# Reordering the steps of a software-pipelined graph layer on TensorE, VectorE and ScalarE

## The edit

Four things are changed, all in the first layer's lists of stages:

- VectorE: `one_hots` goes from lag 1 to lag 2, `add_early` from near the end of the step to its front, and `ordered_norm0` from behind `add_sums` to ahead of it.
- TensorE: `early_sums` goes from behind `message_sums` to ahead of it, and `message_sums` gets one wait more, on the one-hots of its own pair.
- ScalarE: the two Silus of a pair become two stages, and `keep_early` stands between them; `std0` goes to the end.
- Nothing is added to or taken from the computation; the number of instructions on each engine stays as it is, and no stage that issues a DMA is moved.

```diff
-            def messages(k, m, q):
-                u = m % 2
-                for h in range(2):
+            def messages(h):
+                def body(k, m, q):
                     g = 2 * k + h
...
-                  of_pair(1, edge_features), of_pair(0, window_x), of_pair(2, messages),
-                  of_unit(9, lambda j: None if rsqrt_on_pool(j) else std0(j)), of_early(2, keep_early))
+                  of_pair(1, edge_features), of_pair(0, window_x), of_pair(2, messages(0)),
+                  of_early(2, keep_early), of_pair(2, messages(1)),
+                  of_unit(9, lambda j: None if rsqrt_on_pool(j) else std0(j)))
...
             def message_sums(k, m, q):
                 u = m % 2
 
+                pe.wait_ge(oh_made, done(k))
                 pe.wait_ge(sums_added, done(k - 2))
...
-                  of_early(3, early_kept), of_pair(1, turn_ef), of_pair(2, pre_sums), of_early(2, early_rows), (0, NPAIR, keys_taken),
+                  of_early(3, early_kept), of_pair(1, turn_ef), of_pair(2, pre_sums), of_early(2, early_rows),
+                  of_early(3, early_sums), (0, NPAIR, keys_taken),
                   of_unit_in(FIRST_BEFORE, UNITS - 1, 9, hnew_read), of_pair(3, message_sums),
-                  at_steps({4: weight_products}), of_early(3, early_sums),
+                  at_steps({4: weight_products}),
...
-                  of_pair(1, windows), of_pair(1, one_hots(0, sums_ps, oh_made)),
-                  of_pair(2, add_gathered), of_pair(3, add_sums), of_unit(9, ordered_norm0), (0, NPAIR, sort_edges),
-                  of_early(4, add_early), of_early(1, early_hots))
+                  of_early(4, add_early), of_pair(1, windows), of_pair(2, one_hots(0, sums_ps, oh_made)),
+                  of_pair(2, add_gathered), of_unit(9, ordered_norm0), of_pair(3, add_sums), (0, NPAIR, sort_edges),
+                  of_early(1, early_hots))
```

More of the change, by code:

```diff
@@ L1018, in messages @@
                     act.wait_ge(sums_ps, done(k - 2))
-                    a.activation(msg[:, 2 * u + h, :], bank[0][:, :] if h == 0 else gath[:, 2 * m + 1, :], ACT.Silu).then_inc(msg_made, 1)
+                    a.activation(msg[:, 2 * (m % 2) + h, :], bank[0][:, :] if h == 0 else gath[:, 2 * m + 1, :],
+                                 ACT.Silu).then_inc(msg_made, 1)
+                return body
             def hidden0(j, run=0):
```

## The program it belongs to

```
messages = silu(concat(h[src], h[dst], edge_feat) @ W1 + b1) @ W2 + b2
agg      = segment_sum(messages, dst)
h1       = silu(concat(h, agg) @ W3 + b3) @ W4 + b4 + h;   x1 = layernorm(x + h1)

z   = (1 + eps) * x1 + segment_sum(x1[src], dst)
out = layernorm(x1 + relu(layernorm(relu(z @ V1 + c1) @ V2 + c2 + x1)))
```

## Baseline

| what | value |
|---|---|
| median of 3 runs | 1585.11 us (1584.65 to 1585.91) |
| profiled execution, own time | 1584.71 us |
| its span, first to last instruction | 1582.5 us |
| TensorE, VectorE, ScalarE, GpSimd busy | 80%, 68%, 40%, 70% of the span |
| mean granted TensorE clock | 0.896 |

### Its profile

The page is one execution under the profiler, slowest core; times in us unless marked ns, Lnnn a source line. Parts: engine busy times, 40 slices in busy tenths (PEclk is TensorE's granted clock), DMA queues, the critical chain, the costliest instruction groups (busy, mean ns, idle before and its releaser), DMA issues.

```text
span 1582.5 us, 30869 instructions
## 1 busy us (share of the span) xinstructions
PE 1260.8 (80%) x7897; PEld 1067.1 (67%) x7897; DVE 1076.0 (68%) x2404; ACT 635.8 (40%) x1257; POOL 1103.1 (70%) x1164
## 2 busy tenths in 40 slices
PE   6577777777777877778776777778799999999993
PEld 5455656566656765656665666667599999999882
DVE  5688888778656655556555655556657778878766
ACT  3644555555546445445444454446111111111111
POOL 1777777777777777776666666667577777777771
PEclk9788888888888988898889898889799999999996
DMA  5433333333345444444434444432588877778731
GB/s 192 114 89 84 93 92 92 92 94 92 93 81 137 124 116 120 115 128 107 104 104 118 110 114 108 107 100 79 168 257 236 235 229 228 229 224 236 217 109 46
DMA packets 189123, 214.13 MB, mean 135 GB/s; under 512 B 60426, under 2 KB 149517, under 8 KB 189011
## 3 DMA queue, kind: packets, MB, share of 16 engines
q1 hardware_dynamic: 138399, 131.62, 27.7%
q0 software_dynamic: 36352, 74.52, 19.5%
q10 hardware_dynamic: 14260, 6.68, 1.5%
HBM read 202.74 MB, written 9.85 MB: 134 GB/s over the span
## 4 chain that ended last, share of the span: by engine, by line
PE 47%; POOL 17%; issue 13%; DVE 8%; DVEq 5%; ACT 5%; DMA 3%; ACTq 1%; SPq 1%; POOLq 0%
POOL gath L870 17%; PE bank L1409 10%; PE bank L1385 9%; PE bank L1225 6%; PE bank L1211 6%; PE bank L1337 4%; DVEq L1902 4%; PE bank L1215 3%; PE bank L1358 3%; DVE gath L1898 2%; PE bank L1371 2%; ACT L1030 2%; DMA gath<-src_term,src_col 1%; PE bank L1227 1%; PE bank L1197 1%
## 5 line engine op out<-in xcount | busy, mean ns | idle before, releaser
L870 POOL DMA_INDIRECT gath<-src_term,src_col x784 | 751.2, 958 | 300.6 <-issue 222.0
L870 POOL DMA_INDIRECT gath<-layer_input,src_col x336 | 328.2, 977 | 105.9 <-issue 100.6
L1211 PEld LDWEIGHTS bank<-terms_r,terms_l 128*128 128x128 f32 x1568 | 244.8, 230 | 101.0 <-issue 95.9
L1622 DVE TENSOR_TENSOR oh<-bank,dst_rel 128x1024 f32<-128x1024 f32 x140 | 170.7, 1219 | 174.5 <-PE bank L1227 173.9
L1211 PE MATMUL bank<-terms_r,terms_l 128*128 128x128 f32 x1568 | 252.9, 314 | 33.1 <-DVE terms_l L1889 21.8
L1019 ACT ACTIVATE msg<-gath 128x512 f32<-128x512 f32 x98 | 61.7, 629 | 428.7 <-DVE gath L1898 379.7
L1889 DVE TENSOR_SCALAR_CACHE_REDUCE terms_l<-dst_bc,node_col 64x512 f32<-64x512 int32 x196 | 221.7, 1131 | 12.2 <-issue 6.4
L1225 PE MATMUL bank<-oh,msg 128*128 128x128 f32 x1568 | 202.9, 285 | 2.7 <-DVE dst_rows_f L1739 1.5
L1225 PEld LDWEIGHTS bank<-oh,msg 128*128 128x128 f32 x1568 | 196.0, 203 | 3.7 <-DVE dst_rows_f L1739 1.7
L1215 PE MATMUL bank<-gath,ident 128*128 128x512 f32 x196 | 131.8, 761 | 63.4 <-DMA gath<-src_term,src_col 63.4
L1409 PE MATMUL bank<-S 128*128 128x288 f32 x672 | 169.9, 406 | 0.0
(11 more groups left out here) (210 smaller groups left out, 1923.5 us busy)
## 6 DMA issues: line engine op xcount, KB each, us to landing
dst_bc<-in_dst SPq DMA_DIRECT2D x195, 128.0 KB
xT<-sorted_src SPq DMA_DIRECT2D x42, 512.0 KB
xs<-layer_input SPq DMA_DIRECT2D x136, 128.0 KB
gath<-src_term,src_col POOLq DMA_INDIRECT x784
terms_l<-layer_input SPq DMA_DIRECT2D x88, 128.0 KB
terms_r<-layer_input SPq DMA_DIRECT2D x88, 128.0 KB
msg<-layer_input SPq DMA_DIRECT2D x80, 128.0 KB
ef_s<-in_edge_attr SPq DMA_DIRECT2D x97, 64.0 KB
```

The source lines that it names most:

```text
L870: g.indirect_dma_start(out=gath[:, slot, j * D:(j + 1) * D], out_offset=None, in_=table[0:rows, :], in_offset=bass.IndirectOffsetOnAxis(ap ...
L1211: last = mm(bank[h][:, j * D:(j + 1) * D], terms_l[:, u, h, j, :], terms_r[:, u, h, j, :], start=j == 0 or h == 1, stop=h == 1)
L1622: ve_.tensor_tensor(oh[:, u, :, :], iota_ps.unsqueeze(1).to_broadcast(shape), dst_rel[:, ds((k + first) * (2 * CH), 2 * CH)].unsqueeze(2). ...
```

## On the chip

Faster: a run takes 4.2% less time than it did.

| | before | after |
|---|---|---|
| time, median | 1585.19 us | 1519.73 us |
| lowest to highest | 1583.96 to 1587.64, 8 runs | 1517.42 to 1520.6, 8 runs |
| profiled execution: own time, span | 1584.7, 1582.5 us | 1517.8, 1515.6 us |
| first gather of the second layer | 1086.51 | 1030.14 |
| the second layer's first one-hots | 1121.53 | 1054.43 |

The ratio is 0.9584 (95% interval 0.9573 to 0.9594): 4.2% faster. In every trace of this study, those of the experiments too, the second layer takes 459.7 to 461.8 us.

What follows compares the result with a forecast made beforehand. A loop through TensorE, VectorE and ScalarE bound the early stage, gathers the time before it. 1584.7 less 55.6 (gathers) less 11.5 (lag) plus 3.0 (tail) gave 1520.6 us, range 1511 to 1545.

Steps and rivals of the forecast that it cites:

- the tail: First layer's end, last add to first sum of the last pair: 8.5 us against 5.5, 3.0 us more.
- The large term, the gathers: First layer's 256 gathers left at 707.3 us, at 1.264 us each: the second layer's first gather 55.6 us earlier.
- the lag at the end: Last add behind the second layer's first gather: 5 us (2 to 15) against 16.5, saving 11.5 us.
- The loop is cut: Early stage: the moves end the waits around TensorE, VectorE and ScalarE that made steps 11.95 us.
- the change doesn't bite: Rival, early stage: TensorE still waits for ScalarE each step, steps stay 11.95 us, time 1585 us; chance 0.02.
- VectorE's step 9.7, so GpSimd sets the pace: Early stage: VectorE needs 9.7 us a step (9.1 to 9.9), under the gathers' 10.11 us a pair.
- a new loop: Rival: `keep_early` ahead of the second Silu closes another loop, some 8.5 us; if 14.5 every second step, about 1603; chance 0.05.
- the gathers' case: First layer: gathers as the bound, time within 1512 to 1532 us; chance 0.73.
- The sort stage pays for it: From 91 to 495 us: VectorE's lag grows from about 9 to some 23, ending 22 to 32, under 40 us reserve.
- The bridge gathers stay hidden; they would be next: Second layer's sixteen gathers end at 1051 us, before that layer starts at 1057; they would be the next bound.
- VectorE becomes the bound: Rival, early stage: VectorE's step 10.6 us, not 9.7, adds 25 us: about 1546, range 1532 to 1555; chance 0.17.
- Gathers stretch: Rival: each of 784 gathers takes 0.08 us more, the gain goes, time about 1585 us; chance 0.03.

Runs made afterwards that it cites:

- an order with a tail 3 us shorter: The changed kernel with `norm0` put back behind `add_sums` on VectorE, all else as changed; measured 1519.92 us, ratio 0.9595.

## Afterwards

### Why the prediction was right, and where it was not

The forecast was 1520.6 us and faster; the median is 1519.73. The sum, against the profiled execution: the first bridge gather 1030.9 forecast, 1030.14 measured (-0.8); the last add 5 us behind it (2 to 15 in the text), measured 1.3 (-3.7); the tail 8.5, measured 8.54; from the last sum to the second layer 13.0 as before, measured 14.5 (+1.5). That makes 1520.6 - 3.0 = 1517.6, and its own time is 1517.8. The large term, the gathers, is right. That the other terms miss by no more than 3 us together is in part luck: two errors of opposite sign made the lag at the end, and a wait that the text did not have took back 1.5 us.

- *The loop is cut*: so it is. But the prediction gave each move a share in it. The one-hots' move alone cuts it; `keep_early`, `early_sums` and `add_early` bring no time that these runs can tell. The rival that the change doesn't bite is refuted by the waits. One sign of being right did not come: TensorE waits for `early_hots` (19.9) and not for gathers.
- *VectorE's step 9.7, so GpSimd sets the pace*: **this step failed.** The terms that it lists are there: `norm0` makes VectorE stand 2.31 + 0.28 + 1.86 = 4.45 us in a step with an update, where 4.5 were worked out, and from the add to `S` are 5.86 us, where 5.65 were. One is missing. With `early_hots` late in such a step, TensorE's `early_rows` are late (2.67 us of waiting at 788.01), and with them the message sums, for which `add_sums` waits in the next step: 7.9 us in sixteen steps, 0.5 a step. A step is then 6.7 us of work, 2.4 of standing for `norm0` and the loads behind it, 0.5 for this wait and 0.5 for the rest: 10.1 us, and the adds of pairs 46 to 76 are 10.16 us apart. The links are those of the rival *a new loop*; it runs at VectorE's pace. So in the order after VectorE is as slow as the gathers, and what the text gave 0.73 as the gathers' case was a tie.

  TensorE's clock has a part in it. TensorE stands those 2.67 us and works again from 788.01; from 789.10 on, for 3.3 us, its granted clock is 0.50, the lower level, 1.2 GHz. One step later, without such a stand before it, the same work runs at 1.00. Windows of TensorE (busy time and count, clock, DMA):

```profile
789.10:792.40 3.30, 3.30 (x13) 0.50 0.55 156
797.20:801.30 4.10, 4.10 (x33) 1.00 0.38 94
```

  From the start of `early_rows` to the end of the message sums are 5.9 us there (788.01 to 793.90), and 4.1 a step later (797.19 to 801.32).

  Which move opened this path the kernel with ScalarE's list as it was shows. From pair 46 to 58, where in neither kernel VectorE waits for gathers, its adds are 9.54 us apart (526.33 to 640.87), those of the kernel after 10.09 (528.43 to 649.51). The windows of these adds, the kernel after first (columns as before):

```profile
528.40:649.50 121.10, 8.07 (x12) 0.92 0.49 131
```

```profile
526.30:640.90 114.60, 8.09 (x13) 1.00 0.49 137
```

  There VectorE waits for no message sums, where the kernel after has 4.7 us of it, and TensorE for `early_hots` 3.7 us and not 16.7. So `keep_early` ahead of the second Silu, which the text counted among the moves that cut the loop, cost VectorE some 0.5 us a step, and the rival's link through it is real. How much of that is the lower clock and how much the wait itself, no run separates. The time (1519.3) doesn't show it: from pair 60 on the gathers set the pace there (10.1 us a pair up to pair 90), and the last unit's root comes behind the bridge gathers as well.
- *The sort stage pays for it*: right at first, with a lag of 24.9 us at pair 18 where some 23 were worked out. Then the text let it stand at 22 to 32 until 495 us; by then it was 17 (pair 43), and 13 at pair 45. VectorE's part of that stretch was over-sized. The 19.6 us of gaps held two waits of the kernel before that the earlier trace rows doesn't have; the same view shows them:

```profile
DVE gath L1898 <- DMA gath<-src_term,src_col: 5.3, 2, 5.0
DVE ot L2009 <- DVE rstd L2003: 2.5, 14, 0.2
```

  Without these and some small ones 11 us are left, 0.4 a step and not 0.7, and as many after the change; and 13 updates stand 55.2 us in all (30.0 for the root, 22.9 for the loads, 2.3 for the scaling), where 14 times 4.5, 63 us, were put. With the work of the kernel before, 193.2 + 11 + 55.2, that is 259 us and not 276. From pair 45 on the lag should have shrunk by 20 us, and grew to 17 (pair 90). The two errors have opposite signs, which is luck, and in the last steps, without early items, VectorE ran the rest off. The ring of 40 us covered all of it, as forecast: no gather stopped.
- *The bridge gathers stay hidden; they would be next*: they were it already, by 1.1 us. The text looked at the gathers and not at what stands behind them in GpSimd's list, the last unit's root. That is why the tail, sized right, was not the term that decided, and why an order with a tail 3 us shorter gained nothing.
- *VectorE becomes the bound*: in part. Its round is 10.2 us and not 10.6, so its price stayed under the ring.
- *Gathers stretch*: no. 528 gathers take 667.36 us after and 667.40 before, and from 91 to 228 us 110 and 109 of them run, beside 107.8 us and 119.8 us of VectorE's work. By the rule of the Trainium skill's page "SBUF — State Buffer", section "SBUF: two separate sides", instructions of VectorE that take the port pair it shares with GpSimd keep GpSimd from writing descriptors while they run. For the instructions that VectorE runs here the trace shows no such slowing.

### What to carry to other kernels

When a wait closes a loop over several engines, look for the one move that takes the reader a step away from the writer, and try it alone: here it was worth all of the gain, and two of the moves around it (`norm0` and `keep_early`) took VectorE's reserve. Test who sets the pace by making the supposed bound cheaper: leaving out a quarter of the gathers moved one order by 7 us and another by 90 (by the ratios), which equal times had hidden. And when a layer ends, read what stands behind the last transfers in the issuing engine's list, not only the transfers.

### What the runs showed that was not expected

One power operation in GpSimd's program goes with 0.955 to 0.958 us a gather until it has run, and 0.944 to 0.947 from then on; without it, or with a multiplication in its place, 0.944 to 0.945 from the first gather. That is 9 us in 784 gathers, for an operation of 0.73 us. The runs show that it is the operation and not its place; by what means it acts on gathers that run before it, they don't show.
